# Five query products in place of four moved into the attention slots, in a gated cross-attention and adapter block

**Trace summary.** The page is one execution under the profiler, slowest core; times in us unless marked ns, Lnnn a source line. Parts: engine busy times, 40 slices in busy tenths (PEclk is TensorE's granted clock), DMA queues, the critical chain, the costliest instruction groups (busy, mean ns, idle before and its releaser), DMA issues.

```text
span 1361.1 us, 22258 instructions
## 1 busy us (share of the span) xinstructions
PE 1343.0 (99%) x8352; PEld 1116.5 (82%) x8352; DVE 701.5 (52%) x1372; ACT 409.0 (30%) x743; POOL 566.2 (42%) x775
## 2 busy tenths in 40 slices
PE   9999999999999999989999999999999999999999
PEld 8888888888778888778888888888778888888887
DVE  5432433345654545567777777777875243243110
ACT  3312221111112222355555555555451120111100
POOL 0899999999700000445566565655500000000000
PEclk9999999999999999989999999999999999999999
DMA  7898737345347676998877887777442202211011
GB/s 240 247 322 213 193 75 201 139 155 186 124 151 179 163 184 152 261 294 226 229 229 233 229 233 222 220 220 219 173 170 109 78 27 83 78 62 62 32 42 52
DMA packets 188938, 228.16 MB, mean 168 GB/s; under 512 B 26528, under 2 KB 124960, under 8 KB 188832
## 3 DMA queue, kind: packets, MB, share of 16 engines
q1 hardware_dynamic: 162912, 188.46, 46.7%
q10 hardware_dynamic: 25920, 38.28, 9.4%
HBM read 141.74 MB, written 83.89 MB: 166 GB/s over the span
## 4 chain that ended last, share of the span: by engine, by line
PE 69%; POOL 24%; DMA 2%; issue 2%; DVE 1%; ACT 1%; ACTq 1%; SPq 0%; POOLq 0%; DVEq 0%
PE bank L160 13%; PE bank L162 13%; PE bank L161 13%; POOL mixed_part L785 10%; POOL mixed_sum L792 6%; PE bank L1453 5%; PE bank L1473 4%; PE bank L1434 4%; PE bank L1436 4%; PE bank L1488 4%; PE bank L1435 4%; POOL mixed_sum L785 3%; PE bank L349 2%; POOL value_in L792 2%; PE bank L1460 1%
## 5 line engine op out<-in xcount | busy, mean ns | idle before, releaser
L1639 DVE TRANSPOSE_TENSOR_REDUCE part<-bank 128x16 f32<-128x512 f32 x256 | 174.3, 692 | 3.4 <-PE bank L1453 0.8
L1585 ACT ACTIVATE probT<-bank 128x512 f32<-128x512 f32 x256 | 138.9, 595 | 92.8 <-PE bank L1473 89.4
L1434 PE MATMUL bank<-w_hi,oT_hi 128*128 128x512 f32 x256 | 109.3, 427 | 3.3 <-POOL oT_lo L1759 3.0
L1255 DVE SCALAR_TENSOR_TENSOR raw_d<-bank,gates,raw_d 128x512 f32<-128x512 f32 x32 | 24.0, 751 | 167.4 <-PE bank L162 167.4
L160 PE MATMUL bank<-place_b,place_a 128*128 128x512 f32 x256 | 102.2, 399 | 0.4 <-DVE place_c L153 0.4
L160 PE MATMUL bank<-place_a,w_hi 128*128 128x512 f32 x256 | 101.6, 397 | 1.0 <-DVE place_a L153 1.0
L161 PE MATMUL bank<-place_c,place_a 128*128 128x512 f32 x256 | 102.0, 399 | 0.0
L575 DVE SCALAR_TENSOR_TENSOR stage_lo<-bank,bias_mixed,stage_hi 128x512 fp32r<-128x512 f32 x46 | 34.4, 750 | 130.9 <-ACT stage_hi L577 130.9
L160 PE MATMUL bank<-w_hi,yT_hi 128*128 128x512 f32 x256 | 101.8, 398 | 0.0
L1436 PE MATMUL bank<-w_hi,oT_lo 128*128 128x512 f32 x256 | 101.7, 397 | 0.0
L1435 PE MATMUL bank<-w_lo,oT_hi 128*128 128x512 f32 x256 | 101.1, 395 | 0.0
(11 more groups left out here) (241 smaller groups left out, 3076.2 us busy)
## 6 DMA issues: line engine op xcount, KB each, us to landing
k_rows<-stage_hi SPq DMA_DIRECT2D x128, 128.0 KB, 2.6
v_pad<-v_out SPq DMA_DIRECT2D x32, 512.0 KB, 2.6
v_place<-v_pad ACTq DMA_DIRECT2D x64, 256.0 KB, 4.2
tin<-in_ctx_cols SPq DMA_DIRECT2D x26, 512.0 KB, 4.3
k_in<-k_rows SPq DMA_DIRECT2D x64, 192.0 KB, 3.1
q_in<-q_rows SPq DMA_DIRECT2D x128, 96.0 KB, 3.3
q_rows<-wq_own SPq DMA_DIRECT2D x78, 128.0 KB, 2.5
raw_d<-x_mid SPq DMA_DIRECT2D x17, 512.0 KB, 3.3
```

Of the source, the lines that this page charges most:

```text
L1434: pe.matmul(o_bank[out][:], hi[:, c, :], wo_hi[:, k, cols], start=(k == 0), stop=False)
L1585: act.activation(probT[o % NPT][:, i].rearrange("k a p q -> k (a p q)"), two_bank[i][:], ACT.Exp).then_inc(s_exp, 1)
L1639: dve.tensor_reduce(part[o % NS][:, :, 2 * i:2 * i + 2, :].rearrange("k a p b -> k a (p b)"), one_bank[i][:].rearrange("k (a b t) -> k a b ...
```

**Starting point.**

| what | value |
|---|---|
| median of three runs | 1361.57 us |
| time of the profiled execution | 1363.43 us |
| span of the profile | 1361.1 us |
| TensorE busy | 1343.0 us (99%) |
| VectorE busy | 701.5 us (52%) |
| ScalarE busy | 409.0 us (30%) |
| GpSimd busy | 566.2 us (42%) |
| mean granted clock of TensorE | 0.996 of full |

**Reference program.**

```python
# x, ctx: (16, 128, 1024) float32; 16 heads, 4 parts (M) of 16 numbers (dk) each
def proj(x, W, bias):
    y = (x @ W.T + bias).reshape(b, s, H, dk, M)
    return jnp.transpose(y, (0, 2, 1, 3, 4))
qh, kh, vh = proj(q, Wq, bq), proj(k, Wk, bk), proj(v, Wv, bv)
def interfere(x):
    return x + 0.1 * amp[0] * jnp.einsum('bhsdi,hij->bhsdj', x, interference)
qh, kh, vh = (interfere(qh), interfere(kh), interfere(vh))
scores = jnp.einsum('bhqdm,bhkdm->bhqkm', qh, kh) / math.sqrt(dk)
out = jnp.einsum('bhqkm,bhkdm->bhqdm', softmax(scores, axis=3), vh)
attn = transpose_and_reshape(out) @ Wo.T + bo
x = x + tanh(g_xattn) * attn(layernorm(x), ctx, ctx)
x = x + tanh(g_ffn) * ffn(layernorm(x))   # x @ W_org.T plus 8 low-rank experts, softmax-mixed per batch
```

**Modification.**

`LATE` goes from 4 to 5: one more query product (third chunk of the last group) leaves the projection stage, and the late products take slots 0 to 6, 8 to 10 and 12 to 15. With it, a sixth chunk of the output weights is loaded and split in the slots (`WO_SLOTS` becomes 1, 4, 7, 10, 14 and 17), and the third query product of the last group carries the early loads of two octets. The fifth product shares a staging tile with the first. The banks of the late products are swapped, so that the last one lies in the bank that the output projection needs second, and the first matmul of the output projection waits for four late products, not for all. The loads of the feed-forward stage's down weights start two slots ahead in place of four, and four waits of ScalarE move to later slots.

```diff
-        KQ, EARLY, AHEAD, LATE = 8, 4, 4, 4
+        KQ, EARLY, AHEAD, LATE = 8, 4, 4, 5
...
-                        def load_early(act, o=c):
+                        def load_early(act, c=c):
                             act.wait_ge(s_cleared, 2 * EARLY)
-                            first_rows(act, o)
-                            load_kq(act, o, (first_k, second_k, early_k[2], early_k[3])[o],
-                                    early_q[o] if o else first_q, s_kq[o])
+                            for o in range(EARLY)[c:c + 1] if c < KC - LATE - 1 else range(c, EARLY):
+                                first_rows(act, o)
+                                load_kq(act, o, (first_k, second_k, early_k[2], early_k[3])[o],
+                                        early_q[o] if o else first_q, s_kq[o])
...
+            def stage_of(j):
+
+                return (NG * KC - LATE + j) % 4
...
-                    eng.wait_ge(s_qstage[i], 24 * NG * KC - 96)
+                    eng.wait_ge(s_qstage[i], 24 * NG * KC - 192 if i == stage_of(0) else 24 * NG * KC - 96)
...
-            FREE_SLOTS = (0, 1, 2, 3, 4, 5, 6, 8, 9, 10, 12)
+            FREE_SLOTS = (0, 1, 2, 3, 4, 5, 6, 8, 9, 10, 12, 13, 14, 15)
             late_end = [FREE_SLOTS[(8 * j + 7) // 3] for j in range(LATE)]
             WO_SLOTS = [1] + [e + 2 for e in late_end]
-            WO_TILES = (0, 1, 0, 0, 0)
+            WO_TILES = (0, 1, 0, 0, 0, 0)
...
+            def late_bank(j):
+
+                return o_bank[(j + LATE) % 2]
...
-                        if s == (0, 1, at - 2, at - 2, at - 2)[i]:
+                        if s == (at - 2 if i >= 2 else i):
...
-                                sp.wait_ge(s_wolo, 2 * (1, 3, 4)[i - 2])
+                                sp.wait_ge(s_wolo, 2 * (1, 3, 4, 5)[i - 2])
...
-                    n = dn_at(s + 4)
+                    n = dn_at(s + 2)
...
                     if c == 0 and h == 0:
-                        pe.wait_ge(s_llo, LATE)
+                        pe.wait_ge(s_llo, LATE - 1 + out)
...
-                    if s in (FIRST_V + 3, FIRST_V + 5, FIRST_V + 9, FIRST_V + 12):
-                        done = (FIRST_V + 3, FIRST_V + 5, FIRST_V + 9, FIRST_V + 12).index(s)
+                    if s in (FIRST_V + 5, FIRST_V + 8, FIRST_V + 12, FIRST_V + 14):
+                        done = (FIRST_V + 5, FIRST_V + 8, FIRST_V + 12, FIRST_V + 14).index(s)
                         act.wait_ge(s_qstage[done], 24 * NG * KC)
```

More of the change, by code:

```diff
@@ L1004, in late_store @@
                         eng.wait_ge(s_llo, j + 1)
-                        store_rows_of(eng, q_rows, query_stage[j], s_qstage[j], NG - 1, KC - LATE + j, 1, n, first)
+                        store_rows_of(eng, q_rows, query_stage[stage_of(j)], s_qstage[stage_of(j)], NG - 1, KC - LATE + j, 1, n, first)
             def dn_at(s):
@@ L1494, in late_step @@
                 def late_step(j, k):
-                    c, bank = KC - LATE + j, o_bank[j % 2]
+                    c, bank = KC - LATE + j, late_bank(j)
                     if k == 0:
-                        pe.wait_ge(project_line.emptied, project_line.last_use(turn[6 + j % 2]))
+                        pe.wait_ge(project_line.emptied, project_line.last_use(turn[6 + (j + LATE) % 2]))
                         if j >= 2:
@@ L1565, in _ @@
                             act.wait_ge(s_lproj, j + 1)
-                            act.wait_ge(s_qstage[j], 96 * (2 * NG - 1))
+                            act.wait_ge(s_qstage[stage_of(j)], 96 * ((NG * KC - LATE + j) // 4))
                             bias = bias_mixed[:, 1, KC - LATE + j:KC - LATE + j + 1]
-                            act.activation(query_stage[j][0][:], o_bank[j % 2][:], ACT.Identity, bias=bias).then_inc(s_lhi, 1)
+                            act.activation(query_stage[stage_of(j)][0][:], late_bank(j)[:], ACT.Identity, bias=bias).then_inc(s_lhi, 1)
                     if s == TAIL:
@@ L1672, in _ @@
                             dve.scalar_tensor_tensor(
-                                out=query_stage[j][1][:], in0=o_bank[j % 2][:],
+                                out=query_stage[stage_of(j)][1][:], in0=late_bank(j)[:],
                                 scalar=bias_mixed[:, 1, KC - LATE + j:KC - LATE + j + 1],
-                                in1=query_stage[j][0][:].bitcast(F32), op0=ALU.add, op1=ALU.subtract).then_inc(s_llo, 1)
+                                in1=query_stage[stage_of(j)][0][:].bitcast(F32), op0=ALU.add, op1=ALU.subtract).then_inc(s_llo, 1)
                     if s < OCTS:
```

**Predicted.** The prediction took TensorE to bound the stretch just before the hand-over, and a chain of loads and splits the later slots. It summed 1361.6 - 5.2 - 2 + 1.5 = 1355.9 us, predicting 1356 us, range 1351 to 1362 us.

**Effect.** About level: a run takes 0.31% less time than it did.

The kernel with five late products takes 1358.94 us, the median of 20 runs, where the kernel before takes 1362.41 us in 20 runs beside them. The ratio is 0.9969 (95% interval 0.9958 to 0.9980): faster by 0.3%, some 3.5 to 4 us. The single runs of one kernel spread by 8 to 9 us, and the profiled execution of the changed kernel is a short one (1356.28 us), so the two pages alone overstate the gain.

What follows compares the result with a forecast made beforehand.

Steps and rivals of the forecast that it cites:

- the forecast of a gain above 0.3%: Whole kernel: faster by over 0.3% was given a chance of 0.62.
- A product leaves a stretch that TensorE bounds: End of the projection stage: 24 matmuls at 0.217 us leave, taking out 5.2 us.
- The chain behind the load of the fifth weight chunk moves forward as a whole: Slots up to the output projection: the chain hangs on slot 12 and so moves 5.2 us forward.
- The matmuls fit into the slots: Slots 12 to 15: the added 5.2 us of matmuls fit into 8.3 us lost to idle time and low clock.
- Another 2 us from the clock: Between 595 and 615 us: matmuls in idle places keep the clock up part of the time, some 2 of 4.4 us.
- New waiting of 1.5 us at the sixth chunk of weights: Sixth chunk, loaded in slot 15 and needed in slot 17: 1.5 us of new waiting.
- Down weights in time: Feed-forward down weights, loaded two slots ahead, were taken to arrive in time.

Runs made afterwards that it cites:

- all side parts together: The changed kernel with `LATE` back at 4, all else of the change kept: 1365.99 us, ratio 1.0024 to the kernel before.
- each half alone: Kernel before with only down weights loaded two slots ahead: 0.9992; changed kernel with four late products and down weights four slots ahead: 0.9999, both to the kernel before.

**Why the prediction was right, and where it was not.**

The direction, the range and the main term held. Of the smaller terms, the one for the clock was counted twice, and the one for new waiting was too small and in the wrong place; the forecast of a gain above 0.3% held by a hair (0.31%, interval 0.20% to 0.42%), and that is luck.

**A product leaves a stretch that TensorE bounds: right, and it is the main cause.** The prediction took 24 matmuls at 0.217 us, 5.2 us, off the end of the projection stage. In the traces the time from the last transpose of the inputs to the last query copy falls from 27.6 to 22.2 us, by 5.4 us. It is 27.6 or 27.7 us in all four kernels with four late products and 22.1 or 22.2 us in all five with five. The second octet's first products start 31.4 us behind the transpose in the four and 25.9 or 26.0 us in the five. With `LATE` put back to 4 and everything else of the change kept, the kernel took 1365.99 us, and nothing was gained (1.0024, 1.0009 to 1.0039).

**The chain behind the load of the fifth weight chunk moves forward as a whole: right.** The load is issued 598.8 - 525.6 = 73.2 us behind the last transpose before and 592.9 - 524.9 = 68.0 us after: 5.2 us earlier.

**The matmuls fit into the slots: right within the scatter.** From the second octet's start to the first matmul of the output projection four kernels with four late products take 53.3 to 55.8 us (mean 54.2), and three with five, which have 24 matmuls more there, 51.7 to 54.1 us (mean 53.2). With the fifth product left almost empty it is 53.0 us, and that kernel was not measurably faster as a whole (0.9981, 0.9965 to 0.9997, against 0.9969).

**Another 2 us from the clock: counted twice, and not shown as a gain on top.** The prediction let the added matmuls run in the 8.3 us lost to idle time and low clock, and added a gain for the clock that stays up. The clock did stay up in most executions: the mean granted clock is 0.999 (median of 20 runs) where it was 0.996 (35 runs). With the added matmuls left almost empty the clock falls again (0.996 in the median of 12 runs, 0.50 between 595 and 600 us of its trace) and the time is no shorter, so we read the clock as what the matmuls are paid with. What is left for a gain on top is the 1.0 us between the two means above, less than either group scatters.

The executions of one kernel do differ with the clock, though. In the changed kernel the 12 with a mean clock of 0.999 or more take 1357.41 us in the median, the 5 with 0.997 or less 1359.87. With the down weights loaded three slots ahead it is 1357.56 us (7 executions) and 1362.08 us (5), with the banks not swapped 1358.60 us (5) and 1360.88 us (5). The trace of a low one (down weights three slots ahead, 1362.52 us, mean clock 0.995) shows the old wait: ScalarE stands 3.7 us for the fifth chunk of weights, TensorE 3.3 us in front of the output projection, and the clock is 0.61 and 0.71 between 605 and 615 us. So the change doesn't remove that wait; it removes it in some executions. Waiting and low clock come together, and no run here tells what each costs by itself.

The Trainium skill, "TensorE: Matmul & The Clock Gate", section "HAM oscillation — how this bites in real kernels", tells of such a loss in a kernel whose matmuls wait for transfers and then run at the low clock. The trace of the kernel before agrees as far as the clock goes, which is 0.58 to 0.74 behind a stretch that is busy for 3.46 of 5 us; TensorE's own waits there are for ScalarE and VectorE.

**Not in the sum: the swapped banks, worth nothing.** The swap came as bookkeeping for the odd number of late products. It frees the first late step from waiting 1.1 us for the copy of the last query product. But six matmuls later TensorE waits for VectorE's work on the first octet, 1.95 us in place of 0.6, and the second octet starts 26.0 us behind the last transpose with the banks swapped and with the swap undone. The whole times agree with that (0.9969, and 0.9973 with the swap undone, 0.9955 to 0.9991). Two waits have become one longer one, and behind it the granted clock fell to 0.60 for 3 us in three of the four traces with swapped banks; in the one without the swap it stayed at 1.00.

**New waiting of 1.5 us at the sixth chunk of weights: too small, and the wrong place.** What is given back lies behind the start of the output projection. From there to slot 19 the kernels with four late products take 9.7 us in the mean (8.9 to 10.6) and those with five and all their work 11.2 us (10.7 to 11.5). Slots 19 to 27 take 24.3 us (24.2 to 24.3) and 25.7 us (25.4 to 26.0). Together that is 2.9 us. The sixth load is not what ScalarE mainly stalls for: it waits 1.3 us for it in the trace of the changed kernel and not at all with the banks swapped back or the down weights three slots ahead, but for the fifth 0.8, 2.6 and 3.7 us in these three, against 4.5 us before. Without the sixth load the time is the same, 0.9969 (0.9953 to 0.9984), though its trace has 1.5 us less behind the first output matmul than the mean of the others (10.5 + 24.9 for 11.2 + 25.7), so it may hold up to half of the 2.9. In slots 19 to 27 TensorE waits for other engines' work and for transfers, where its longest wait with four late products is 0.2 us. In the changed kernel the waits are for small transfers of the maxima, 615 to 640 us:

```profile
PEld bank L1482 <- DMA q_in<-neg: 1.1, 2, 0.7
...
PEld bank L1482 <- DMA early_q<-neg: 0.6, 1, 0.6
```

These 1.7 us of waiting weight loads are about the 1.2 us by which the eight slots are longer. With the banks swapped back it is the same two transfers (1.1 and 1.0 us); with the down weights three slots ahead the waits there are for VectorE and ScalarE (1.0 and 0.7 us). What all of them share is fuller transfers: the DMA engines' mean busy share in slots 19 to 27 is 0.79 to 0.83 in the four kernels with four late products and 0.92 to 0.97 with five. In the 107 us from the hand-over on they move 29.11 MB for 27.25 before, and the loads of keys (k_in) take 3.8 us to land for 3.2, those of queries (q_in) 4.6 for 3.6. The Trainium skill, "DMA: Bandwidth & Descriptors", section "Queues, rings and completion order", says that the descriptors of one issuing engine's transfers are consumed in ring order on each DMA engine. By that a transfer of 8 KB would stand behind the large ones issued ahead of it; the trace has one that took 7.86 us, which fits, but no run shows the order itself. No run took the stores of the fifth product away either, so their share isn't measured.

**Down weights in time: right.** Their later loads alone gave 0.9992 (0.9974 to 1.0011) on the kernel before, and one slot more in the changed kernel 0.9966 (0.9948 to 0.9985).

**The sum.** Measured terms: 5.4 for the product, 0 for the bank, 1.0 for the slots up to the output projection, 2.9 given back: 3.5 us, where the runs say 3.5 (medians) to 4.2 us (1 - 0.9969 of 1362.41). Only the 5.4 is sharp. The other two are means over three traces of kernels that differ a little, and their three traces scatter: with the changed kernel's own trace in place of the means the sum is 5.8 us, with the two others 2.6 and 2.0 us. The close agreement is luck. The prediction's 5.2 + 2 - 1.5 = 5.7 us was too large by 1.5 to 2.2 us, of which the second crediting of the clock put in about 1 and the waiting in the later slots 1.4. What stays open: how the 2.9 us divide between the sixth load, its split on GpSimd and the added stores; what the clock alone is worth; and whether all side parts together cost something (1.0024, 1.0009 to 1.0039, with four late products; each half alone 0.9992 and 0.9999).

**What to carry to other kernels.**

Work moved out of a stretch that an engine bounds is worth its full pace there (here 24 matmuls, 5.4 us), and its price in the new place must be asked of what paces that place. Where a chain of other engines does, idle time and low clock can be filled, but count them once: either as room for the work or as a gain. A wait taken away at the start of a stage is worth something only if the next step isn't held by another: here 1.1 + 0.6 us of waiting became one wait of 1.95 us. And when work moves, its stores and loads move too, and with them the transfers of the stage that it moves into get fuller (here 0.79 to 0.83 busy became 0.92 to 0.97).

**What the runs showed of the hardware that was not expected.**

The time to the last transpose differs by up to 3.6 us between profiles (524.1 to 527.7 us), and the two at the ends are kernels that differ only in when loads far behind it are issued, while the 27.6 or 22.2 us behind it repeat to 0.1 us. An effect of 1 us can be read from marks within a trace where 12 runs of the whole kernel leave an interval of 4 to 5.5 us. The mark has to lie behind the next common wait, however: at the first late step the swapped banks look like a gain of 1.3 us, at the second octet like none.

Between kernels the granted clock is no measure of time won: the changed kernel and the one with its fifth product nearly empty differ in the median clock (0.999 and 0.996) and not, within the intervals, in time. Between executions of one kernel it goes with the time: of the kernel before, 17 executions with a mean clock of 0.997 take 1361.24 us in the median and 5 with 0.995 take 1365.23.
